# A four-layer graph network: where setup waits, where norm statistics are taken, and how three node stages are buffered

**Profiler page.** One profiled execution on the slowest core, in us unless ns is written; L12 is line 12 of the kernel. 1 busy time (PEld: TensorE's weight loads), 2 busy tenths in 40 slices (PEclk: granted clock), 3 DMA queues, 4 the chain that ended last, 5 costly groups with the idle time before them and its releaser, 6 DMA issues. The chain is left out here.

```text
span 6364.2 us, 104079 instructions
## 1 busy us (share of the span) xinstructions
PE 3647.0 (57%) x22797; PEld 2940.9 (46%) x22798; DVE 3787.6 (60%) x8547; ACT 1423.8 (22%) x3669; POOL 3726.1 (59%) x3791
## 2 busy tenths in 40 slices
PE   5848888888795333333344444443066745567656
PEld 4636666666563333333332222222055645556555
DVE  7957888888796344444444444444678854444443
ACT  5825555555003000000010000000033321111111
POOL 0037777777210777777337777777044427777772
PEclk9959999999897555555665555555589866665567
DMA  3058888988441112111158888888554422222221
GB/s 104 0 140 279 286 282 278 284 282 273 100 102 43 53 52 52 52 52 52 33 170 273 270 277 268 272 272 238 92 140 136 130 59 58 58 58 58 58 58 40
DMA packets 906173, 920.69 MB, mean 145 GB/s; under 512 B 329848, under 2 KB 744650, under 8 KB 905994
## 3 DMA queue, kind: packets, MB, share of 16 engines
q1 hardware_dynamic: 754906, 542.66, 30.6%
q0 software_dynamic: 138544, 371.96, 18.4%
q10 hardware_dynamic: 12672, 5.51, 0.4%
HBM read 678.28 MB, written 241.47 MB: 145 GB/s over the span
## 5 line engine op out<-in xcount | busy, mean ns | idle before, releaser
L1504 POOL DMA_INDIRECT edges_kv<-kv,edges_idx x896 | 925.7, 1033 | 462.3 <-issue 271.6
L954 POOL DMA_INDIRECT by_src<-edges_rows,edges_pos x832 | 895.2, 1076 | 259.8 <-issue 251.8
L2070 POOL DMA_INDIRECT sum_rows<-table,sum_idx x832 | 806.5, 969 | 355.8 <-issue 253.3
L1260 POOL DMA_INDIRECT sum_rows<-table,sum_idx x832 | 789.0, 948 | 377.7 <-issue 251.4
L1337 PE MATMUL sum_p_sum<-sum_hot,sum_rows 128*128 128x128 f32 x1664 | 387.5, 427 | 664.3 <-DMA sum_rows<-table,sum_idx 664.3
L1337 PEld LDWEIGHTS sum_p_sum<-sum_hot,sum_rows 128*128 128x128 f32 x1664 | 359.8, 328 | 692.2 <-issue 692.2
L1583 DVE TENSOR_TENSOR edges_kv<-edges_kv,edges_ekv 128x1024 f32<-128x1024 f32 x224 | 264.9, 1224 | 617.9 <-DMA edges_kv<-kv,edges_idx 617.9
L2169 PE MATMUL sum_p_sum<-sum_hot,sum_msg 128*128 128x128 f32 x1664 | 383.3, 424 | 410.6 <-DVE a_acc L2129 404.6
L1316 DVE TENSOR_TENSOR a_acc<-a_acc,sum_p_sum 128x128 f32 x832 | 233.9, 281 | 547.1 <-PE sum_p_sum L1337 545.7
L2169 PEld LDWEIGHTS sum_p_sum<-sum_hot,sum_msg 128*128 128x128 f32 x1664 | 358.9, 328 | 431.2 <-issue 431.2
L726 PE MATMUL edges_p_attr<-k_wekv,edges_attr 128*128 128x256 f32 x1664 | 472.1, 433 | 144.9 <-ACT edges_rows L801 144.8
(11 more groups left out here) (376 smaller groups left out, 7726.8 us busy)
## 6 DMA issues: line engine op xcount, KB each, us to landing
edges_ekv<-by_src SPq DMA_DIRECT2D x112, 1024.0 KB
v<-edges_kv SPq DMA_DIRECT2D x112, 512.0 KB, 4.0
sum_vv<-v SPq DMA_DIRECT2D x112, 512.0 KB, 3.9
edges_attr<-in_attr128T SPq DMA_DIRECT2D x104, 512.0 KB
edges_near<-h_in SPq DMA_DIRECT2D x832, 48.0 KB
sum_rows<-by_src SPq DMA_DIRECT2D x112, 264.0 KB, 3.0
edges_src_b<-rel SPq DMA_DIRECT2D x112, 256.0 KB
edges_dst_b<-dst SPq DMA_DIRECT2D x104, 256.0 KB
```

The costliest lines, as they stand in the source:

```text
L954: nc.gpsimd.indirect_dma_start(Dr.by_src0, bass.IndirectOffsetOnAxis(pos[:, q, j:j + 1], 0), rows[:, q % 2, j, :], None).then_inc(scattere ...
L1260: nc.gpsimd.indirect_dma_start(rows[:, q, j, :], None, Dr.table, bass.IndirectOffsetOnAxis(idx[:, q, j:j + 1], 0)).then_inc(fetched[q], 16)
L1504: nc.gpsimd.indirect_dma_start(kv[:, q, j, :], None, Dr.kv, bass.IndirectOffsetOnAxis(idx[:, q, j:j + 1], 0)).then_inc(fetched[q], 16)
L2070: nc.gpsimd.indirect_dma_start(rows[:, q, j, :], None, Dr.table, bass.IndirectOffsetOnAxis(idx[:, q, j:j + 1], 0)).then_inc(fetched[q], 16)
```

**Old kernel.**

| what | value |
|---|---|
| median of 3 runs | 6378.31 us (6374.46 to 6380.26) |
| the profiled execution's own time, and its span | 6365.47 us, 6364.2 us |
| TensorE, VectorE, ScalarE, GpSimd busy | 57%, 60%, 22%, 59% of the span |
| mean granted TensorE clock | 0.701 of full speed |
| DMA, highest of 40 slices of 159 us | 286 GB/s |
| TensorE busy, granted clock, in the slices of the filter edges | 0.8, 0.9 |
| first aggregation of the first norm starts | 336.8 us |

**Computes.**

```python
def _layernorm(x, axis=-1, eps=1e-05):
    m = jnp.mean(x, axis=axis, keepdims=True)
    v = jnp.var(x, axis=axis, keepdims=True)
    return (x - m) / jnp.sqrt(v + eps)
...
    # in each of the layers: e runs over 106250 edges, sorted by dst; 6250 nodes of 128 features
    h = jnp.maximum(_layernorm(x, axis=-1), 0.0)
    x = x + _L0_gnn_ref(h, edge_attr_32, edge_weight, ...)   # edge filters, segment sum by source, two products per node
    h = jnp.maximum(_layernorm(x, axis=-1), 0.0)
    x = x + _L1_gnn_ref(h, ...)   # h + relu(segment_sum((h @ W)[src] * norm, dst) + b)   ("gcn")
    h = jnp.maximum(_layernorm(x, axis=-1), 0.0)
    x = x + _L2_gnn_ref(h, edge_attr_128, ...)   # q, k, v = h @ Wq, h @ Wk, h @ Wv; edge attention; (v - agg) @ W_out
    h = jnp.maximum(_layernorm(x, axis=-1), 0.0)
    x = x + _L3_gnn_ref(h, edge_attr_16, ...)   # "gine":
        # e = (edge_feat @ We1 + be1) @ We2 + be2;  pooled = segment_sum(relu(e + h[src]), dst)
        # h = (1 + eps) * h + pooled
        # out = bn(relu(bn(h @ Wm1 + bm1)) @ Wm2 + bm2)
```

**Modification.** Setup issues only the three edge tables, and VectorE waits for these; the other loads are issued in the histogram stage, which waits for them at its end. The scaling of `K.mix` moves to the stage of the rows of ends. `bn_stats` of each block moves out of the norm stages to the stage that writes the block (for the first norm, to the rows of ends) and goes to `K.stats`, which all stages share; a norm stage is left with 49 `bn_aggr` and the arithmetic behind them. The node stages before attention, after gcn and after gine are written out without a loop on the engines, with two buffers and with TensorE's next step issued ahead; the last one takes 4 blocks at a time (and one at the end), with products 512 columns wide. Calls and buffers follow suit.

```diff
@@ -93,12 +93,10 @@
-def setup(nc, A, K, s):
-
+def node_inputs(A, K):
+
     pairs = [
         (K.x[:], A["x"].rearrange("(b p) d -> p b d", p=P)),
-        (K.src_i[:], A["src"]), (K.dst_i[:], A["dst"]), (K.ew[:], A["ew"]),
...
+    return pairs
+
+
+def setup(nc, A, K, s):
+
+    loaded, made, tidy, blank, lanes = s.sem("loaded"), s.sem("made"), s.sem("tidy"), s.sem("blank"), s.sem("lanes")
     with nc.Block() as block:
         @block.sync
         def _(sp):
+            sp.dma_start(K.src_i[:], A["src"]).then_inc(loaded, 16)
+            sp.dma_start(K.dst_i[:], A["dst"]).then_inc(loaded, 16)
+            sp.dma_start(K.ew[:], A["ew"]).then_inc(loaded, 16)
             sp.wait_ge(blank, 3)
-            for to, of in pairs:
-                with nc.allow_non_contiguous_dma("vectors of weights, once"):
-                    sp.dma_start(to, of).then_inc(loaded, 16)
 
@@ -153,10 +157,9 @@
             nc.vector.memset(K.w_f1[:], 0.0).then_inc(blank, 1)
...
-            dve.wait_ge(loaded, 16 * len(pairs))
+            dve.wait_ge(loaded, 48)
             nc.vector.tensor_copy(K.ends[:, :, 0], K.src_i[:])
             nc.vector.tensor_copy(K.ends[:, :, 1], K.dst_i[:])
-            nc.vector.tensor_scalar(K.mix[:], K.mix[:], float(HD) ** -0.5, None, ALU.mult)
@@ -373,7 +376,12 @@
         @block.sync
         def _(sp):
             sp.dma_start(Dr.by_src0[EP:EP2, :].rearrange("(t p) f -> p t f", p=P), K.pad_row[:].unsqueeze(1).broadcast_to([P, T2 - T, XR])).then_inc(wiped, 16)
+            pairs = node_inputs(A, K)
+            for to, of in pairs:
+                with nc.allow_non_contiguous_dma("vectors of weights, once"):
+                    sp.dma_start(to, of).then_inc(loaded, 16)
             sp.wait_ge(wiped, 16)
+            sp.wait_ge(loaded, 16 * len(pairs))
 
@@ -438,6 +446,9 @@
             dve.wait_ge(t_ready, 1)
             for c, n in chunks:
                 nc.vector.tensor_copy(turned[0:n, c, :], at(p_t, c, n)).then_inc(c_ready, 1)
+            nc.vector.tensor_scalar(K.mix[:], K.mix[:], float(HD) ** -0.5, None, ALU.mult)
+            for i in range(NI):
+                step_stats(nc, K, i)
@@ -473,27 +484,23 @@
+def step_stats(nc, K, i):
+
+    for r in range(i * R, (i + 1) * R):
+        nc.vector.bn_stats(K.stats[:, r, :], K.x[:, r, :])
+
+
 def layer_norm_stats(nc, K, s):
 
-    st = s.sb("stats", [P, R, 6])
     mv = s.sb("mean_var", [P, NB, 2])
-    mv_r = s.sb("mean_var_r", [P, R, 2])
-    tick, have, aggregated, copied, chain, root = (s.sem(n) for n in ("tick", "have", "aggregated", "copied", "chain", "root"))
+    aggregated, chain, root = (s.sem(n) for n in ("aggregated", "chain", "root"))
     with nc.Block() as block:
         @block.vector
         def _(dve):
-            dve.sem_inc(copied, 1)
-            with nc.vector.Fori(0, NI) as i:
-                for r in range(R):
-                    nc.vector.bn_stats(st[:, r, :], K.x[:, bass.ds(i * R + r, 1), :].rearrange("p a d -> p (a d)")).then_inc(have, 1)
-                dve.wait_ge(copied, i + 1)
-                dve.wait_ge(have, i * R + R)
-                dve.sem_inc(tick, 1)
-                for r in range(R):
-                    nc.vector.bn_aggr(mv_r[:, r, :], st[:, r, :]).then_inc(aggregated, 1)
-                dve.wait_ge(aggregated, i * R + R)
-                nc.vector.tensor_copy(mv[:, bass.ds(i * R, R), :], mv_r[:]).then_inc(copied, 1)
-            dve.wait_ge(copied, NI + 1)
+            for b in range(NB):
+                ins = nc.vector.bn_aggr(mv[:, b, :], K.stats[:, b, :])
+            ins.then_inc(aggregated, 1)
+            dve.wait_ge(aggregated, 1)
             nc.vector.tensor_scalar(K.rstd[:], mv[:, :, 1], LN_EPS, None, ALU.add).then_inc(chain, 1)
@@ -1182,9 +1189,14 @@
                 if i < NI - 1:
                     nc.vector.tensor_tensor(out=x(i + 1), in0=x(i + 1), in1=bias[:].unsqueeze(1).broadcast_to([P, R, D]), op=ALU.add).then_inc(biased, 1)
                     soft(i + 1)
+                if i:
+                    dve.wait_ge(added, i)
+                    step_stats(nc, K, i - 1)
                 dve.wait_ge(o_ready, i + 1)
                 dve.wait_ge(biased, i + 1)
                 nc.vector.tensor_tensor(out=x(i), in0=x(i), in1=p_o[i % 2][:, 0:R * D].rearrange("p (r d) -> p r d", d=D), op=ALU.add).then_inc(added, 1)
+            dve.wait_ge(added, NI)
+            step_stats(nc, K, NI - 1)
 
 
 def nodes_before_gcn(nc, K, Dr, s):
@@ -1340,46 +1352,51 @@
 
 def nodes_after_gcn(nc, K, s):
 
-    sums, t, z = s.sb("sums", [D, R * P]), s.sb("t", [P, R, D]), s.sb("z", [P, R, D])
-    p_o = s.ps("p_o", [P, 1024])
-    s_ready, o_ready, t_ready, z_ready, added, tick = (s.sem(n) for n in ("s", "o", "t", "z", "added", "tick"))
+    C = R * P
+    sums, t, z = s.sb("sums", [D, 2, C]), s.sb("t", [P, R, D]), s.sb("z", [P, R, D])
+    p_o = [s.ps(f"p_o{h}", [P, 1024]) for h in range(2)]
+    s_ready, o_ready, t_ready, z_ready, added = (s.sem(n) for n in ("s", "o", "t", "z", "added"))
     with nc.Block() as block:
         @block.scalar
         def _(act):
-            with nc.scalar.Fori(0, NI) as i:
-                act.wait_ge(o_ready, i + 1)
-                act.sem_inc(tick, 1)
-                nc.scalar.copy(sums[:], K.acc[:, in_step(i)]).then_inc(s_ready, 1)
+            for i in range(NI):
+                if i > 1:
+                    act.wait_ge(o_ready, i - 1)
+                nc.scalar.copy(sums[:, i % 2], K.acc[:, i * C:(i + 1) * C]).then_inc(s_ready, 1)
 
         @block.tensor
         def _(pe):
-            pe.sem_inc(o_ready, 1)
-            with nc.tensor.Fori(0, NI) as i:
+            for i in range(NI):
                 pe.wait_ge(s_ready, i + 1)
-                pe.wait_ge(t_ready, i + 1)
+                if i > 1:
+                    pe.wait_ge(t_ready, i - 1)
                 for r in range(R):
-                    mm = nc.tensor.matmul(p_o[:, r * D:(r + 1) * D], sums[:, r * P:(r + 1) * P], K.w1[:], start=True, stop=True)
+                    mm = nc.tensor.matmul(p_o[i % 2][:, r * D:(r + 1) * D], sums[:, i % 2, r * P:(r + 1) * P], K.w1[:], start=True, stop=True)
                 mm.then_inc(o_ready, 1)
 
         @block.vector
         def _(dve):
-            dve.sem_inc(t_ready, 1)
-            dve.sem_inc(added, 1)
-            with nc.vector.Fori(0, NI) as i:
-                x = K.x[:, bass.ds(i * R, R), :]
-                dve.wait_ge(o_ready, i + 2)
-                nc.vector.tensor_tensor(out=t[:], in0=p_o[:, 0:R * D].rearrange("p (r d) -> p r d", d=D),
-                                        in1=K.dinv[:, bass.ds(i * R, R)].unsqueeze(2).broadcast_to([P, R, D]), op=ALU.mult).then_inc(t_ready, 1)
-                dve.wait_ge(t_ready, i + 2)
-                dve.wait_ge(added, i + 1)
+            for i in range(NI):
+                x = K.x[:, i * R:(i + 1) * R, :]
+                dve.wait_ge(o_ready, i + 1)
+                if i:
+                    dve.wait_ge(z_ready, i)
+                nc.vector.tensor_tensor(out=t[:], in0=p_o[i % 2][:, 0:C].rearrange("p (r d) -> p r d", d=D),
+                                        in1=K.dinv[:, i * R:(i + 1) * R].unsqueeze(2).broadcast_to([P, R, D]), op=ALU.mult).then_inc(t_ready, 1)
+                if i:
+                    dve.wait_ge(added, i)
+                    step_stats(nc, K, i - 1)
+                dve.wait_ge(t_ready, i + 1)
                 nc.vector.tensor_tensor(out=z[:], in0=t[:], in1=K.b1[:].unsqueeze(1).broadcast_to([P, R, D]), op=ALU.add).then_inc(z_ready, 1)
                 dve.wait_ge(z_ready, i + 1)
                 nc.vector.scalar_tensor_tensor(out=x, in0=z[:], scalar=0.0, in1=x, op0=ALU.max, op1=ALU.add).then_inc(added, 1)
+            dve.wait_ge(added, NI)
+            step_stats(nc, K, NI - 1)
 
 
 def nodes_before_attention(nc, K, Dr, s):
 
-    hs, hT, rest = s.sb("h", [P, R, D]), s.sb("hT", [P, R, D]), s.sb("rest", [P, 4, D])
+    hs, hT, rest = s.sb("h", [P, 2, R, D]), s.sb("hT", [P, 2, R, D]), s.sb("rest", [P, 4, D])
     kv = s.sb("kv", [P, 2, 4, 2 * D])
     p_t, p_q, p_kv = s.ps("p_t", [P, 1024]), s.ps("p_q", [P, 2, 4, D]), s.ps("p_kv", [P, 2, 2, 2, 2 * D])
     h_ready, turned, copied, made, q_kept, kv_kept, tick = (s.sem(n) for n in ("h", "t", "copied", "made", "q", "kv", "tick"))
@@ -1388,58 +1405,78 @@
     with nc.Block() as block:
         @block.scalar
         def _(act):
-            for c in range(2):
-                act.sem_inc(stored[c], 16)
-            act.sem_inc(kv_kept, 2)
-            with nc.scalar.Fori(0, NI) as i:
-                act.wait_ge(copied, i + 1)
-                normed(nc, K, act, i, hs, tick).then_inc(h_ready, 1)
+            def keep(i):
+
                 for c, (r, n) in enumerate(parts):
-                    act.wait_ge(made, 2 * i + c + 3)
-                    act.wait_ge(stored[c], i * 16 + 16)
+                    act.wait_ge(made, 2 * i + c + 1)
+                    if i:
+                        act.wait_ge(stored[c], i * 16)
```

(200 more changed lines are left out.)

**Estimate beforehand.** The prediction took the kernel as stages between barriers, each bounded by its longest engine; setup 28, norms 31 net, before attention 28 and after gine 16 sum to 103 us, from 6378 to 6275 us, range 6252 to 6303.

**After the run.** New time over old: 0.9781, so faster.

The changed kernel takes 6239.04 us (median of 8 runs, 6234.51 to 6248.09) against 6378.68 us; the ratio is 0.9781, 95% interval 0.9771 to 0.9792: 139.6 us faster, and 13 us below the range that I gave. The profiled execution took 6237.02 us, with a span of 6235.8; the two profiled spans lie 128.4 us apart, since the one before (6364.2) was faster than all eight timed ones of its kernel.

The account below looks back on a forecast made before the run.

Parts of the forecast that it names:

- setup: Setup: VectorE would wait for only the three edge tables, an estimated 10 us, other loads hidden in the next stage; gain 28 us.
- norms: The four norm stages: 15 us saved in each, 60 in all; net 31 us after the statistics' cost in other stages.
- stages add: Whole kernel: with a barrier between stages, what a stage saves is saved in full; the gains sum to 103 us.
- TensorE's 8.2 us remain: After gine: with ScalarE out of the chain, TensorE's products bound the 10.33 us step; 15 us over seven steps, stage gain 16.
- half to two thirds is hard to hide: Statistics moved into stages other than around gcn, 10 us each: about this share of their time comes back.
- The second buffers: Around gcn: two buffers alone give nothing, as VectorE bounds the stage.
- bounded by TensorE or VectorE: Before attention: an overlapped step falls from 14.0 us to one engine's 8.5 to 11; gain 28 us over seven steps.
- The way to slower: Filter edges: other timing costs TensorE's clock, one tenth less granted giving 6400 us; chance of slower 0.02.

**Why it gained more than forecast.**

The forecast was 103 us, to 6275 us with a range of 6252 to 6303; the kernel took 6239.0, a gain of 139.6. The gain comes from work and waits taken off the path between barriers, in every group of stages that was touched: setup 31.9 us, norms 47.3 net of what came back elsewhere, before attention 20.8, after gine 35.2, in sum 135.2. The excess over the forecast sits after gine (19 us, 13 of them TensorE's clock) and in the norms (16); setup gave 4 more, before attention 7 less. Some 4 us of the 139.6 lie in no touched stage's time; where isn't shown, and the two traces are single executions.

Putting one part back cost about what its stages had gained. Each put-back has two prices, by the bare medians and by the gain on its own runs of the kernel before: the stage after gine 36 and 38 us (35 in the traces), the norms 48 and 55 (47), setup 25 and 32 (32). They lie up to 7 us apart, which is how well a whole time tells a part here; the stages' own times in the traces are closer.

- **Right: stages add, and setup.** Setup was put at 28 us and gave 31.9: VectorE began on the tables at 6.39 us, not at an estimated 10. The other loads are now in the histogram stage, which took 271.13 us before and 271.25 after; in four of six traces with the loads there it took 274.15, so they may cost up to 3 us.
- **The step that failed most: "TensorE's 8.2 us remain" after gine.** I took 3.14 us of wide and 5.02 of narrow products as TensorE's fixed work for seven blocks and forecast 16 us; the stage gave 35.2. The 5.02 us were slow because TensorE had idled some 2 us for ScalarE just before, in each step: the granted clock read 1.00 in the gap and 0.66 in the products behind it. With the old stage kept and the gap filled with useless products the same products took 3.12 us at a clock of 1.00 instead of 4.92. In the changed kernel seven blocks take 6.13 us (3.50 for four), not 8.2. From the first narrow product to the end of the last the stage went from 67.0 to 39.2 us: of these 27.8 us some 13 are the clock (1.9 us in each of seven steps) and 13 the waits (2.2 in each of six), which I had. The rest is 6.6 us at the start, where the first wide products now run while the constants of the batch norms are worked out (first narrow product after 6.0 us and not 12.6), and 0.8 us at the end, where I had put 2. The form with 512 columns isn't the cause: cut back to 128 columns the kernel took 6238.5 us.
- **The second: "half to two thirds is hard to hide" of the moved statistics.** The norm stages gave 64.3 us (60 forecast), but only 17.0 came back and not 29, of 40 moved. In the rows of ends 9.56 us of statistics cost 1.7, because VectorE had stood idle there for 8.17 us while stores drained; after the filter, where VectorE had been busy for 22 of 44 us, they cost 2.0; after attention, busy for 26 of 35, 6.1. After gcn VectorE bounds the stage and nearly all came back, as forecast: 8.1 us. The second buffers there gave 0.9 us by themselves, where I had put nothing.
- **The third, the other way: before attention a step was "bounded by TensorE or VectorE", each 8.5 to 11 us.** It gave 20.8 us and not 28. Both halves of the step were wrong: in the changed stage of 81.8 us TensorE was busy for 52.3 and VectorE for 47.1, so 7.5 and 6.7 us a step, and the step took 10.5 to 12.0. That it began inside 8.5 to 11 is luck. What bounds it is a loop: ScalarE copies keys and values before it norms the next blocks, and TensorE turns those before it projects the ones that are ready, 3.59 us idle in the step. With ScalarE's norm put ahead of the copies, and nothing else, the step is 7.69 us and the kernel takes 6221.3.
- **The way to slower did not occur.** The filter edges took 1232.4 us before and 1235.5 after, with eight or nine tenths granted in both.

Open: the edge stage of attention took 1243 us in the one trace before and 1248 to 1259 in the seven traces with the change, with the same code. Whether that is the chip's spread or an effect of a few us isn't settled; it goes against the gain, and it is the main part of why the two profiled spans differ by 128.4 us while the touched stages gained 135.2.

**What to carry to other kernels.**

A duration in a serial step need not be the engine's fixed work when the engine has just idled (0.179 us a pass here behind a gap, 0.112 elsewhere in the same step): compare two groups of like products at different places of a step, and read the granted clock of each, before taking one as the floor of an overlapped step. Before work moves into another stage, read how long that stage's engine stands idle and for what: statistics of 10 us cost 1.7 under a drain of stores and 8.1 where the same engine bounds the stage. And in a pipelined stage look for an engine's program order that puts the next step's work behind the last one's copies: the loop that it closed here took 10.5 us and more, with no engine busy for more than 7.5 us of a step.

**What the runs showed of the hardware.**

A gap of 2.2 us in which TensorE did nothing (8.1 us of products around it in each step of 10.2) was enough, in all seven steps, for the narrow products behind it to run at a mean granted clock of 0.67, with 0.176 us a pass instead of 0.111; the clock read 1.00 in the gap itself, so the loss shows only in what follows. Useless products in the gap raised it to 1.00 and shortened the stage from 82.6 to 78.6 us though TensorE had 3.4 us more to do in each step.
